# A recommendation tower on one core: Gram blocks of four samples without gaps, their dots taken to z through DRAM, and another order of work in the first pair of tiles

### What does this kernel compute?

```python
e = jnp.stack([tbl_0[ids[:, 0]], ..., tbl_25[ids[:, 25]]], axis=1)      # (2048, 26, 128)
sd = jnp.einsum('bfd,bd->bf', e, dense)
ss = jnp.einsum('bfd,bgd->bfg', e, e)
iu, ju = jnp.triu_indices(26, k=1)
z = jnp.concatenate([dense, sd, ss[:, iu, ju]], axis=1)
h = jnp.concatenate([z, dense], axis=1)                                 # (2048, 607)
h = jnp.maximum(h @ W_top1 + b_top1, 0.0)                               # W_top1 (607, 512)
h = jnp.maximum(h @ W_top2 + b_top2, 0.0)                               # W_top2 (512, 256)
y = h @ W_top3                                                          # (256, 1)
```

### What does the change do?

For all tiles but the last, `feats` holds each block of four samples in 27 x 4 contiguous columns (vector outer, sample inner). The Gram matmul takes the 104 columns of vectors 1 to 26 as weights and the 104 columns of vectors 0 to 25 as moving data. The whole 104 x 104 result is copied, half the blocks by VectorE and half by ScalarE, one instruction each for eight blocks. SyncE then stores, in four DMAs (one for each sample position in a block), the products within one sample to a DRAM tensor `within`, waits for them to land, and loads `z` from it in eleven DMAs. `dots` is no longer split between the two tiles of a pair, so the first copy of a tile waits for the stores of the tile before. The last tile keeps the earlier layout and way. A sample's place in its tile changes (the four of a block are now 32 apart), and one of the two fills of the gap columns goes. In the first pair VectorE makes the one-hots of pairs 2 and 3 before it splits their tables, and forms `w1d` before the first one-hot of the next pair; ScalarE rounds tables 4 and 5 after its first copy of gathered rows, and 6 and 7 after its second of looked-up ones.

```diff
--- before.py
+++ after.py
@@ -113,6 +113,13 @@
     LAYER1_AFTER_LAST = (0, 1, 2, 2)
 
     QUEUES = ("sp", "act", "pool")
+
+
+
+    BLOCKS = P // PER
+    WIDE = NF * PER
+    GRAM = (NF - 1) * PER
+
     HALF = 8
     HALVES = P // PER // HALF
 
@@ -145,9 +152,11 @@
         row_of32 = sb("row_of32", [P, CHMAX])
         hot_ids = sb("hot_ids", [P, ids_at[-1]], i32)
         onehot = [sb(f"onehot{v}", [K, max(chunks[i] * wide[i] for i in range(v, NH, 2))], fp32r) for v in range(2)]
-        feats = [sb(f"feats{u}", [P, P * PAD]) for u in range(2)]
-
-        dots = sb("dots", [P, (NF - 1) * P])
+        feats = [sb(f"feats{u}", [P, (BLOCKS * WIDE, P * PAD)[u]]) for u in range(2)]
+
+        dots = sb("dots", [P, GRAM * BLOCKS])
+        within = [nc.dram_tensor(f"within{u}", [NF - 1, NF - 1, P], fp32, kind="Internal").ap()
+                  for u in range(2)]
         z = [sb(f"z{u}", [P, ZC * P]) for u in range(2)]
         w1d = sb("w1d", [P, N1])
         w1z = sb("w1z", [P, ZC * N1])
@@ -189,6 +198,7 @@
         gram_ready = sem("gram_ready")
         gram_copied_dve = sem("gram_copied_dve")
         gram_copied_act = sem("gram_copied_act")
+        within_stored = sem("within_stored")
         packed = [sem(f"packed{u}") for u in range(2)]
         last_packed = [sem(f"last_packed{c}") for c in range(ZC)]
         packed_by_pool = [sem(f"packed_by_pool{c}") for c in range(ZC)]
@@ -258,10 +268,10 @@
             eng.dma_start(hot_ids[:, first:last], io["hot_ids"][bass.ds(k, 1), first:last].partition_broadcast(P)) \
                .then_inc(loaded, 16)
 
-        def pack_piece(eng, u, piece, done):
+        def pack_last_piece(eng, piece, done):
             f, width, g, n, c, row = piece
-            eng.dma_start(z[u][row:row + n * width, c * P:(c + 1) * P],
-                          dots[u * PAD + g:u * PAD + g + n, f * P:(f + width) * P]).then_inc(done, 16)
+            eng.dma_start(z[1][row:row + n * width, c * P:(c + 1) * P],
+                          dots[g:g + n, f * P:(f + width) * P]).then_inc(done, 16)
 
         last_pieces = {queue: pieces[i::len(QUEUES)] for i, queue in enumerate(QUEUES)}
 
@@ -269,7 +279,7 @@
             eng.wait_ge(gram_copied_dve, HALVES * TILES + 2)
             eng.wait_ge(gram_copied_act, HALVES * TILES + 2)
             for piece in last_pieces[queue]:
-                pack_piece(eng, 1, piece, (packed_by_pool if queue == "pool" else last_packed)[piece[4]])
+                pack_last_piece(eng, piece, (packed_by_pool if queue == "pool" else last_packed)[piece[4]])
 
         @block.sync
         def _(sp):
@@ -296,8 +306,14 @@
             def pack(u, t):
                 sp.wait_ge(gram_copied_dve, HALVES * (t + 1) + 2)
                 sp.wait_ge(gram_copied_act, HALVES * (t + 1) + 2)
-                for piece in pieces:
-                    pack_piece(sp, u, piece, packed[u])
+                for j in range(PER):
+                    of_j = dots[j:GRAM:PER, j * (NF - 1) * BLOCKS:(j + 1) * (NF - 1) * BLOCKS]
+                    sp.dma_start(within[u][:, :, j * BLOCKS:(j + 1) * BLOCKS],
+                                 of_j.rearrange("g (f c) -> g f c", c=BLOCKS)).then_inc(within_stored, 16)
+                sp.wait_ge(within_stored, 16 * PER * (t + 1))
+                for f, width, g, n, c, row in pieces:
+                    sp.dma_start(z[u][row:row + n * width, c * P:(c + 1) * P],
+                                 within[u][g - 1:g - 1 + n, f:f + width]).then_inc(packed[u], 16)
 
             def pair(k):
                 if there(2 * k + 2):
@@ -341,19 +357,30 @@
             over_pairs(pool, pair)
             pack_last(pool, "pool")
 
-        def copy_gram(copy, u, h, js):
-
-            dst = dots[u * PAD:u * PAD + NF, :].rearrange("g (f c j) -> g c f j", f=NF - 1, j=PER)
+        def copy_gram(copy, h, half):
+
+            at = half * HALF // 2
+            src = gp[h % 2][0:GRAM, :].rearrange("p (c n) -> p c n", c=HALF)[:, at:at + HALF // 2, 0:GRAM]
+            dst = dots[0:GRAM, :].rearrange("p (j f c) -> p f j c", j=PER, c=BLOCKS)
+            at += h * HALF
+            return copy(dst[:, :, :, at:at + HALF // 2], src.rearrange("p c (f j) -> p f j c", j=PER))
+
+        def copy_last_gram(copy, h, js):
+            dst = dots[0:NF, :].rearrange("g (f c j) -> g c f j", f=NF - 1, j=PER)
             src = gp[h % 2][:, :].rearrange("p (c n) -> p c n", c=HALF)
             for j in js:
                 last = copy(dst[:, h * HALF:(h + 1) * HALF, :, j],
                             src[j * PAD:j * PAD + NF, :, j * (NF - 1):(j + 1) * (NF - 1)])
             return last
 
-        def copy_features(copy, u, src, fs):
-            dst = feats[u][:, :].rearrange("d (b f) -> d f b", f=PAD)
+        def copy_features(copy, t, u, src, fs):
+            if there(t + 1):
+                dst = feats[u][:, 0:BLOCKS * WIDE].rearrange("d (c f j) -> d f j c", f=NF, j=PER)
+                src = src.rearrange("d f (j c) -> d f j c", j=PER)
+            else:
+                dst = feats[u][:, :].rearrange("d (b f) -> d f b", f=PAD)
             for at, f, n, step in progressions(fs):
-                last = copy(dst[:, f:f + (n - 1) * step + 1:step, :], src[:, at:at + n, :])
+                last = copy(dst[:, f:f + (n - 1) * step + 1:step], src[:, at:at + n])
             return last
 
         @block.vector
@@ -391,12 +418,12 @@
             dve.wait_ge(first_ids_loaded, 16)
             stage_rows(0, 0)
 
-            for u in range(2):
-                dve.memset(feats[u][:, :].rearrange("d (b f) -> d b f", f=PAD)[:, :, NF:], 0.0).then_inc(setup_done, 1)
+
+            dve.memset(feats[1][:, BLOCKS * WIDE:], 0.0).then_inc(setup_done, 1)
             dve.memset(ones[:, :], 1.0).then_inc(setup_done, 1)
             dve.wait_ge(row_of_ready, 1)
             copy(row_of32[:, :], row_of[:, :]).then_inc(setup_done, 1)
-            dve.wait_ge(setup_done, 4)
+            dve.wait_ge(setup_done, 3)
             make_onehot(0, 0)
 
             def relu2(t):
@@ -425,7 +452,11 @@
                     relu2(t - 3)
                 for h in range(HALVES):
                     dve.wait_ge(gram_ready, HALVES * t + h + 1)
-                    copy_gram(copy, u, h, (0, 1)).then_inc(gram_copied_dve, 1)
+                    if h == 0 and there(t - 1):
+
+                        dve.wait_ge(within_stored, 16 * PER * t)
+                    (copy_gram(copy, h, 0) if there(t + 1) else copy_last_gram(copy, h, (0, 1))) \
+                        .then_inc(gram_copied_dve, 1)
                     if h == 0 and there(t - 3) and there(t + 1):
                         relu2(t - 3)
                 if not there(t + 1):
@@ -457,17 +488,17 @@
                 for s in range(2, 4):
                     split_step(s)
                 for i in range(2, NH):
+                    make_onehot(0, i)
                     for f in HOT_PAIRS[i]:
                         split_step(hot.index(f))
-                    make_onehot(0, i)
                 dve.wait_ge(ids_loaded, 16)
                 next_rows(0, 0)
                 copy_grams(0, 0)
+                dve.wait_ge(weights_loaded, 16 * len(weight_loads))
+                dve.tensor_tensor(w1d[:, :], w1d[:, :], h1[:, :], ALU.add).then_inc(w1d_ready, 1)
                 make_onehot(1, 0)
                 next_rows(1, 0)
                 copy_grams(1, 1)
-                dve.wait_ge(weights_loaded, 16 * len(weight_loads))
-                dve.tensor_tensor(w1d[:, :], w1d[:, :], h1[:, :], ALU.add).then_inc(w1d_ready, 1)
                 make_onehot(1, 1)
 
             def pair(k):
@@ -497,7 +528,7 @@
         @block.scalar
         def _(act):
             act.sem_inc(gram_copied_act, 2)
-            act.wait_ge(setup_done, 4)
+            act.wait_ge(setup_done, 3)
 
             def copy(dst, src):
                 return act.activation(dst, src, ACT.Copy)
@@ -505,14 +536,14 @@
             def empty_cold(k, u, i):
                 b, turn = bank_and_turn(k, u, i)
                 act.wait_ge(tp_ready[b], turn + 1)
-                copy_features(copy, u, tp[b][:, :].rearrange("d (f b) -> d f b", b=P), COLD_GROUPS[i]) \
+                copy_features(copy, 2 * k + u, u, tp[b][:, :].rearrange("d (f b) -> d f b", b=P), COLD_GROUPS[i]) \
                     .then_inc(tp_copied[b], 1)
 
             def empty_hot(k, i):
                 b, turn = bank_and_turn(k, "hot", i)
                 act.wait_ge(tp_ready[b], turn + 1)
                 for u in range(2):
-                    last = copy_features(copy, u, tp[b][:, :].rearrange("d (f u b) -> d u f b", u=2, b=P)[:, u],
+                    last = copy_features(copy, 2 * k + u, u, tp[b][:, :].rearrange("d (f u b) -> d u f b", u=2, b=P)[:, u],
                                          HOT_PAIRS[i])
                 last.then_inc(tp_copied[b], 1)
 
@@ -527,13 +558,17 @@
 
             def place_dense(u, t):
 
```

(26 more changed lines are left out.)

### What did one profiled run look like?

The page is one execution under the profiler, slowest core; times in us unless marked ns, Lnnn a source line. Parts: engine busy times, 40 slices in busy tenths (PEclk is TensorE's granted clock), DMA queues, the critical chain, the costliest instruction groups (busy, mean ns, idle before and its releaser), DMA issues.

```text
span 414.2 us, 8478 instructions
## 1 busy us (share of the span) xinstructions
PE 378.8 (91%) x3202; PEld 371.7 (90%) x3202; DVE 287.4 (69%) x498; ACT 210.3 (51%) x387; POOL 280.2 (68%) x298
## 2 busy tenths in 40 slices
PE   0647868998999999999999999999999999999997
PEld 0646858998999999999999999999999999999996
DVE  5979185972989278964889188964889187954163
ACT  2246374145753576346653476436753475426640
POOL 5877777777777777777777677776777677770010
PEclk9959988899999999999999999999999999999999
DMA  7997422233222422233222422232222422220000
GB/s 204 271 253 254 154 64 65 72 84 126 70 62 64 161 58 66 70 91 119 68 60 64 151 57 64 74 99 100 74 61 61 149 62 62 69 58 9 20 13 8
DMA packets 20895, 38.21 MB, mean 92 GB/s; under 512 B 7238, under 2 KB 13348, under 8 KB 19980
## 3 DMA queue, kind: packets, MB, share of 16 engines
q0 software_dynamic: 9312, 18.92, 17.2%
q1 hardware_dynamic: 11390, 18.96, 15.8%
q10 hardware_dynamic: 174, 0.07, 0.1%
HBM read 34.83 MB, written 0.01 MB: 84 GB/s over the span
## 4 chain that ended last, share of the span: by engine, by line
PE 77%; DVE 11%; DMA 4%; issue 3%; ACT 3%; SPq 1%; DVEq 0%
PE tp L598 29%; PE gp L628 21%; PE h1p L640 9%; PE tp L609 7%; PE h2p L650 6%; DVE onehot L386 5%; DMA dots<-in_tbl 4%; DVE dots L349 4%; PE h1p L638 3%; ACT feats L503 2%; DVE h L406 1%; SPq L284 1%; DVE table_part L437 1%; PE gp L735 1%; DVE h2w L410 1%
## 5 line engine op out<-in xcount | busy, mean ns | idle before, releaser
L327 POOL DMA_INDIRECT rows<-in_tbl,idx x288 | 277.6, 964 | 93.8 <-issue 85.0
L386 DVE TENSOR_SCALAR onehot<-hot_ids,row_of 125x516 fp32r<-125x516 int32 x272 | 180.4, 737 | 2.3 <-DMA hot_ids<-in_hot_ids 1.7
L598 PE MATMUL tp<-onehot,table_part 125*128 125x256 f32 x1088 | 143.0, 292 | 22.3 <-DVE table_part L437 19.4
L503 ACT ACTIVATE feats<-tp 128x256 f32<-128x256 f32 (+2 forms) x176 | 103.9, 735 | 110.1 <-PE tp L598 97.6
L598 PEld LDWEIGHTS tp<-onehot,table_part 125*128 125x128 f32 x1088 | 136.8, 197 | 23.9 <-issue 20.2
L628 PE MATMUL gp<-feats 128*123 128x104 f32 x1024 | 118.2, 274 | 5.4 <-ACT feats L503 4.3
L628 PEld LDWEIGHTS gp<-feats 128*123 128x123 f32 x1024 | 114.4, 191 | 7.5 <-issue 5.0
L349 DVE COPY dots<-gp 27x208 f32<-27x208 f32 x128 | 73.4, 574 | 67.9 <-PE gp L628 65.5
L503 ACT ACTIVATE dots<-gp 27x208 f32<-27x208 f32 x128 | 75.5, 590 | 45.7 <-PE gp L628 44.7
L640 PE MATMUL h1p<-z,w1z 126*128 126x128 f32 x360 | 50.0, 274 | 0.0
L609 PE MATMUL tp<-ident,rows 128*128 128x128 f32 x288 | 45.5, 277 | 4.4 <-ACT feats L503 4.1
(11 more groups left out here) (40 smaller groups left out, 56.6 us busy)
## 6 DMA issues: line engine op xcount, KB each, us to landing
hot_ids<-in_hot_ids SPq DMA_DIRECT2D x7, 1038.0 KB
rows<-in_tbl,idx POOLq DMA_INDIRECT x288, 2.6
rows<-in_tbl SPq DMA_DIRECT2D x2, 448.0 KB
dots<-in_tbl SPq DMA_DIRECT2D x2, 448.0 KB
hot_ids<-in_hot_ids SPq DMA_DIRECT2D x1, 778.5 KB
w1z<-in_W_pairs SPq DMA_DIRECT2D x1, 768.0 KB, 14.6
dense<-in_dense_by_tile SPq DMA_DIRECT2D x1, 640.0 KB, 4.5
z<-dots SPq DMA_DIRECT2D x16, 39.0 KB
```

What stands on the lines that cost most here:

```text
L327: pool.indirect_dma_start(rows[u][:, row_at[f] * D:(row_at[f] + 1) * D], None, io[f"tbl_{f - 1}"][:, :], bass.IndirectOffsetOnAxis(idx[u][ ...
L386: made = dve.tensor_scalar(to, found, row_of32[0:K, c:c + 1], None, ALU.is_equal)
L503: return act.activation(dst, src, ACT.Copy)
L598: last = pe.matmul(tp[b][:, m * 2 * P:(m + 1) * 2 * P], part[:, rows_at:rows_at + D], onehot[v][:, hots:hots + 2 * P], start=c == 0 and n ...
```

### How fast was the old version?

| | |
|---|---|
| time, median of 3 | 414.93 us (414.38 to 415.18) |
| profiled execution, its own time | 415.97 us |
| span of the profile | 414.2 us |
| mean granted clock of TensorE | 0.975 |
| TensorE busy | 378.8 us (91%) |
| VectorE busy | 287.4 us (69%) |
| ScalarE busy | 210.3 us (51%) |
| GpSimd busy | 280.2 us (68%), 288 gathers |
| copies of Gram blocks | VectorE 128 of 574 ns, ScalarE 128 of 590 ns |
| TensorE busy from 254 to 300 us | 45.73 of 46.00 us |
| Gram of tile 12 begins, Gram of tile 14 begins | 328.91 us, 375.19 us |

### Faster or slower?

Run time went down by 3.8%.

The changed kernel takes 400.86 us (400.42 to 400.95) against 415.06 us of the kernel before on the same chip: ratio 0.962, 95% interval 0.959 to 0.966. Its profiled execution took 400.95 us, with a span of 399.1. Timed again on another chip it took 400.53 us against 417.18 us: ratio 0.961, interval 0.959 to 0.963. The kernel before takes 2 us more on that chip than on the first.

What follows compares the result with a forecast made beforehand. TensorE was taken to bound the kernel where the change acts. 414.9 - 15 (Gram passes) - 3 (first-pair order) + 2 and 2 (DRAM detour: waits, end) + 1 (gathers) = 402 us, range 395 to 417.

Steps and rivals of the forecast that it cites:

- the Gram matmul's weight: Gram passes on TensorE: paced by the weight load, 107 ns falls to 91 ns with 104 weight columns, saving 15 us.
- the stream of gathers: GpSimd's 36 gathers of a pair: 45 us, above TensorE's new pace; their lead mostly absorbs that, costing 1 us.
- The order of work in the first pair: First pair of tiles: table splits before one-hots, and the w1d sum, held up work; the new order saves 3 us.
- The halved number of Gram copies: Copies of the Gram result: halving their number saves only idle engines' time, so no gain was counted.
- The detour through DRAM: Dots stored to and loaded from DRAM: 2 us of waits over the kernel, and 2 us at the end.
- The strongest case against: Stores to DRAM: 4 us or more each, next Gram stands 7 us in eight pairs, 453 us; slower overall 0.16.

### Why was the prediction right on the time and wrong on several of its terms?

**The main cause: the Gram matmul's weight is 104 columns wide instead of 123.** I had read the pass as paced by its weight load, not by its moving columns, and expected 91 ns in place of 107, 15 us in all. The width proved right: the changed kernel's pass takes 91.5 ns, 960 passes save 960 x 15.6 ns = 15.0 us, and the busy time of the Gram falls from 118.2 to 102.9 us (95.9 for the 960 passes and 7.0 for the last tile, which keeps its form). Reading 123 weight columns again, with everything else of the change in place, brought the pass back to 107.1 ns and the kernel to 409.49 us, where the changed kernel takes 400.53 and the kernel before 417.1 to 417.2. So 8 to 9 of its 14 to 17 us hang on the 19 columns alone, the rest of their 15 us being waited away at gathered rows and at `z`, and the gaps between the moving columns had nothing to do with it. That it is the load of the weights, and not the equally wide result, was not separated. The Trainium skill, "TensorE: Matmul & The Clock Gate", section "LDWEIGHTS (loading the stationary operand)", gives a load as about its columns divided by 1.2, in ns; an estimate from it is 102.5 ns for 123 columns and 86.7 ns for 104. The traces agree on the slope, 15.6 ns for 19 columns against 15.8, and lie about 5 ns above it at both widths.

**The step that failed most: the stream of gathers.** The prediction computed the cadence rightly, 36 gathers of 1.25 us in 45 us for a pair against a new pace of TensorE of some 44 us, and then priced it at 1 us, in the belief that the gathers' lead would absorb it. In the changed kernel TensorE waits 7.7 us for gathered rows (11.1 us in a second profile). Two things had been left out. Before, the lead grew by 46.2 - 45 = 1.2 us a pair; with TensorE's own pace at 43.8 us it shrinks, and the pairs settle at 45.1 us. And the lead was small at its start: before the change, tile 1's last gather was issued at 53.02 us, landed some 2.6 us later and was used at 59.44. The change moved TensorE forward there and that gather back, to 55.08 us, and TensorE stood 4.04 us. Leaving out one of eighteen gathers in each tile, with TensorE's work unchanged, took the kernel from 400.5 to 393.0 us. That run shows the floor and what it hides: some 7.5 us, of which about 1.5 us is the part of a higher granted clock in the first pair that the floor had hidden as well.

**The order of work in the first pair** was priced at 3 us. Alone, on the kernel before, it was worth 4.0 us (413.16 against 417.12). Beside the new Gram it was worth nothing that could be measured: 400.02 us without it, 400.53 with it. With one gather less in each tile it was worth about 2 us again (392.96 against 395.09). So the term was nearly right for the kernel before, and in the changed one its gain is waited away at the gathers. Adding it to the Gram's gain was the mistake. The new order also holds up two gathers more in the first pair (see the last section), which is where the 2.1 us delay of tile 1's last gather comes from; the prediction had not seen that cost.

**The halved number of Gram copies** was said to save only idle engines' time. The traces point to them saving TensorE time as well: with the new layout and copies, but the wide weights, a pair takes 45.77 us instead of 46.24, and the difference lies in the Gram phases, where the profile before shows TensorE's last quarter of a Gram waiting for a bank to be copied (0.18 us in an odd tile). Over seven pairs that is 3.3 us. The kernel with the new order alone took 413.16 us, and that with the new layout, copies and way through DRAM as well, but wide weights, 409.49: 3.7 us, in which the parts are not separated.

**The detour through DRAM** was given 2 us of waits at the next Gram's first copy and 2 us at the end. The loads of `z` began 5.5 to 5.9 us after the first store in twelve of fifteen tiles, 6.7 us in two and 7.4 us in one, below or at the low end of the estimate of 7 to 9; the copies never held TensorE up in the changed kernel (with the earlier order of the first pair they did once, for 0.34 us, after VectorE had waited 2.15 us for the stores), layer 1 waited 0.92 us once for `z`, and at the end its wait was nil: the last load of tile 14 was issued by 382.2 us and layer 1 began at 384.10, right behind the last Gram. The strongest case against, stores of 4 us or more each and 453 us in all, did not come: an issue of a store took 0.82 us, about as much as one of a piece of `z` (0.76 us).

**Why the sum came out at 402 against 400.9** all the same: the missing waits of the detour (3 of its 4 us) and the copies' gain (about 3 us) set off the gathers' 7.7 us in place of 1 us. Put together from the runs, 15.0 for the passes, 4.0 for the order and 3.3 for the copies, less 7.7 for rows and 0.9 for `z`, make 13.7 us, where 14.2 were measured. The time was in the range for one right large term and errors that cancelled, and that they cancelled was luck.

### What carries over to other kernels?

Compare passes of different shapes in one profile before pricing a narrower matmul: if fewer moving columns did not shorten it, the weight's width may be what to cut. When the bottleneck engine is sped up, put the period of every other engine's stream beside the new period, not its busy share. GpSimd was 68% busy before and 71% after, and yet the floor: its gathers of 0.94 us stand 0.30 us apart, and it is idle at the end. And once such a floor is reached, gains elsewhere no longer add; a gain measured alone says little about its worth in company.

### What did the runs show of the hardware that was not expected?

- An issue of a store with 676 runs of 128 bytes (26 x 26) cost SyncE 0.82 us (median of 60, 0.79 to 1.61), where the issues of the pieces of `z`, 2 to 39 KB each, have a median of 0.76 us, and the landing of four such stores took 5.5 to 7.4 us from the first issue, beside a stream of gathers. The DMA packets of the kernel rose from 20,895 to 62,235 and the gathers' cadence stayed at 0.94 + 0.30 us from the second pair on.
- Single gathers take 1.25 to 3.1 us instead of 0.94, all in the first 70 us: three in the profile before, five in each profile of the changed kernel, 36 in the eight traces. Three of the changed kernel's, from GpSimd's timeline:

```profile
27.34 2.23 POOL L343 DMA_INDIRECT rows<-in_tbl,idx  x1 [0.30 <-issue]
...
36.11 2.84 POOL L343 DMA_INDIRECT rows<-in_tbl,idx  x1 [0.30 <-issue]
...
51.76 1.77 POOL L343 DMA_INDIRECT rows<-in_tbl,idx  x1 [0.30 <-issue]
```

  Each of the 36 overlaps an operation of VectorE on two operands, the subtraction that splits a table or the sum that makes `w1d`, and ends 0.8 us after it: here the operations end at 28.75, 38.13 and 52.70 us, the gathers at 29.57, 38.95 and 53.53. Beside the one-hots and the copies of Gram blocks alone none is long. All five traces of the new order have the gather of 2.2 us near 27 us, that of the order alone on the kernel before among them, and none of the three with the earlier order has it. So these gathers go with VectorE's work, and the short stores are not needed for them. It is read from the traces; no run moved such an operation alone, and in the profile before the sum for `w1d` at 71.94 us held up no gather.
- The granted clock of TensorE in the first 75 us differs between executions of the same kernel: from 30 to 45 us it was 0.84 in one profile of the changed kernel and 0.94 in the other, and the same forty passes took 6.48 and 4.96 us. Where the gathers are the floor, that difference did not reach the end (399.1 and 398.7 us).
